# Short scattered records, an accumulating final scatter, and a new order of the four engines' work

**Profile.** How to read it: one execution, slowest core, us unless ns; L and a number is a source line. 1 busy time by engine, 2 the same in 40 slices (tenths; PEclk the granted TensorE clock), 3 DMA queues, 4 the chain that set the end, 5 groups by cost and what they waited for, 6 DMA issues and landing times. The chain is left out here.

```text
span 836.7 us, 16471 instructions
## 1 busy us (share of the span) xinstructions
PE 783.0 (94%) x5261; PEld 699.5 (84%) x5261; DVE 605.3 (72%) x1563; ACT 581.4 (69%) x1080; POOL 298.3 (36%) x335
## 2 busy tenths in 40 slices
PE   8697899999999999999999999999999999999765
PEld 6487798988989898898989898898889889897655
DVE  4776769687776869687676968777685978767371
ACT  3745768686876869686776868687686967677242
POOL 3213425243342515243341524334251533434012
PEclk9889999999999999999999999999999999999888
DMA  5311212212130211213120221212021121313012
GB/s 180 130 51 28 82 28 72 76 46 101 33 113 14 88 45 46 101 33 113 33 88 25 75 71 46 101 33 101 22 85 50 46 101 33 113 26 97 25 39 89
DMA packets 25581, 56.07 MB, mean 67 GB/s; under 512 B 3861, under 2 KB 12629, under 8 KB 25560
## 3 DMA queue, kind: packets, MB, share of 16 engines
q0 software_dynamic: 9920, 32.88, 13.0%
q1 hardware_dynamic: 15640, 22.93, 8.6%
HBM read 26.34 MB, written 29.46 MB: 67 GB/s over the span
## 5 line engine op out<-in xcount | busy, mean ns | idle before, releaser
L405 POOL TENSOR_TENSOR rstd<-arg,neg_half 128x4 f32<-128x4 f32 x48 | 64.6, 1345 | 300.4 <-DVE arg L798 300.4
L586 ACT ACTIVATE act<-ps,early 128x256 f32<-128x256 f32 x128 | 53.5, 469 | 57.6 <-PE ps L281 52.5
L279 PE MATMUL ps<-ys_hi,w_hi 128*128 128x256 f32 x256 | 76.2, 298 | 10.2 <-DVE ys_lo L836 10.2
L787 DVE BATCH_NORM_STATS2 stats<-ps 128x6 f32<-128x256 f32 x64 | 24.4, 423 | 79.5 <-PE ps L281 79.5
L888 DVE TENSOR_TENSOR gate<-ps,gate 128x512 f32<-128x512 f32 x64 | 44.3, 691 | 47.7 <-PE ps L1255 47.3
L428 POOL DMA_INDIRECT by_rank<-rec,slot x64 | 65.9, 1029 | 28.9 <-issue 16.4
L1214 PE MATMUL ps<-w_hi,hid_hi 128*128 128x256 f32 x256 | 72.6, 283 | 3.6 <-DVE hid_lo L841 3.6
L396 POOL DMA_INDIRECT rows<-in_table,ids_now x68 | 67.2, 988 | 19.1 <-issue 18.3
L280 PE MATMUL ps<-w_o_hi,v_or_gated_lo 128*128 128x256 f32 x256 | 73.6, 288 | 0.0
L279 PE MATMUL ps<-w_o_hi,v_or_gated_hi 128*128 128x256 f32 x256 | 73.6, 287 | 0.0
L609 ACT ACTIVATE v_or_gated_hi<-gate 128x512 fp32r<-128x512 f32 x64 | 40.0, 625 | 48.2 <-DVE gate L888 48.2
(11 more groups left out here) (181 smaller groups left out, 2649.8 us busy)
## 6 DMA issues: line engine op xcount, KB each, us to landing
sel<-by_rank SPq DMA_DIRECT2D x16, 514.0 KB, 3.7
out<-rec SPq DMA_DIRECT2D x16, 512.0 KB, 2.9
rec<-in_w_w SPq DMA_DIRECT2D x4, 512.0 KB, 6.9
rows<-in_table,ids_now POOLq DMA_INDIRECT x68, 3.8
by_rank<-rec,slot POOLq DMA_INDIRECT x64
late<-in_late SPq DMA_DIRECT2D x1, 640.0 KB
v<-in_w_v SPq DMA_DIRECT2D x1, 512.0 KB, 3.4
v<-in_w_g SPq DMA_DIRECT2D x1, 512.0 KB, 4.5
```

Of the source, the lines that this page charges most:

```text
L279: eng.matmul(o, lhs[0], rhs[0], start=start, stop=False, skip_group_check=shared)
L405: done(pool.tensor_tensor(rstd[i][:, :], arg[i][:, :], neg_half[:, :], ALU.pow), f"rstd{i}")
L586: done(sc.activation(act[:, g % 2, TOP * (f % 2):TOP * (f % 2) + TOP], ps[:, 5 + 2 * (g % 2), half(f)], ACT.Gelu_apprx_tanh, bias=b_1[:, f ...
```

**Old kernel.**

| | before |
|---|---|
| median of three runs | 836.88 us (836.15 to 838.11) |
| the profiled execution's own time | 838.47 us |
| its span in the profile | 836.7 us |
| busy: TensorE, VectorE, ScalarE, GpSimd | 783.0, 605.3, 581.4, 298.3 us |
| load of `sel` (514 KB), issue to landing | 3.7 us, median |
| store of `base` (512 KB), issue to landing | 2.9 us, median |
| final scatter: one issue on GpSimd; issue to landing | 984 ns; 2.4 us, median |
| mean share of the DMA engines in 400 to 450 us | 0.19 |

**Reference program.**

```python
h = embed(x)                                   # (16, 512, 256), times sqrt(256)
a = layer_norm(h)                              # no gain; then the block's own norm
u = _ln(a, ln1_w, ln1_b)
qk, v, gate = silu(u @ Wqk.T + bqk), silu(u @ Wv.T + bv), silu(u @ Wg.T + bg)
quad_q, lin_q, quad_k, lin_k = rope(qk * gamma + beta)
attn = relu(quad_q @ quad_k.T / 64 + bias) ** 2        # in groups of 64
out = gate * (attn @ v + lin_q @ (lin_k.T @ v / n)) @ Wo.T + bo
h = h + _ln(out, ln2_w, ln2_b)                 # x2 in the kernel
y = layer_norm(h)
scores = y @ w_router
top, idx = top_k(scores, 256)
ffn = gelu(y[idx] @ W1 + b1) @ W2 + b2
return h + y.at[idx].add(sigmoid(top) * ffn)   # h + y is "base" in the kernel
```

**Modification.** The record loses `base` (258 floats instead of 514), and `base` gets a buffer of its own, which `x2` now shares in place of a part of `gate`. The final scatter adds to the output rows (`compute_op=ALU.add`), and `result` only multiplies by the weight. The scatter of records waits for y, token, weight and slot, no longer for base; the token numbers are written ahead of it. SyncE issues the load of `sel` ahead of the store of `base`. ScalarE makes `base` after the kv products. Beside that, the calls in the steps of ScalarE, VectorE and TensorE stand in a new order. The buffers' places (`final` in one buffer with `sel`) follow from it.

```diff
 SLOT_TILES = TOP // P
-WEIGHT, TOKEN = 2 * D, 2 * D + 1
-REC = 2 * D + 2
+WEIGHT, TOKEN = D, D + 1
+REC = D + 2
...
         qk_act = gate[:, 0:2, :]
-        x2 = gate[:, 2:4, :].rearrange("p a (b d) -> p (a b) d", d=D)
         scaled = sb("scaled", [P, 2, SEQ])
...
         y = rec[:, :, 0:D]
-        base = rec[:, :, D:2 * D]
-        sel = sb("sel", [P, SLOT_TILES, REC])
+        base = sb("base", [P, TILES, D])[:, :, :]
+        x2 = base
+        by_slot = sb("by_slot", [P, SLOT_TILES * (REC + D)])
+        sel = by_slot[:, 0:SLOT_TILES * REC].rearrange("p (k n) -> p k n", n=REC)
+        final = by_slot[:, SLOT_TILES * REC:].rearrange("p (k n) -> p k n", n=D)
         junk = sb("junk", [P, SEQ])
...
         raw_g = v[:, 2:4, :]
-        raw_o = sel[:, :, :].rearrange("p k n -> p (k n)")[:, 0:HC * D].rearrange("p (c n) -> p c n", c=HC)
-
-        rec_flat = rec[:, :, :].rearrange("p t n -> p (t n)")
-        rec_half = [rec_flat[:, REC * 2 * i:REC * 2 * i + F] for i in range(2)]
+        raw_o = by_slot[:, 0:HC * D].rearrange("p (c n) -> p c n", c=HC)
+
+        rec_half = [x[:, :, :].rearrange("p t n -> p (t n)")[:, 0:F] for x in (rec, base)]
         raw_1 = [x.rearrange("p (c n) -> p c n", c=1) for x in rec_half]
...
+            load_selected(0)
             store_base(0)
-            load_selected(0)
             with sp.Fori(1, BATCHES) as b:
+                load_selected(b)
                 store_base(b)
-                load_selected(b)
             sp.wait_ge(s_stored, 16 * BATCHES)
...
+            def put_token(b):
+                scattered(pool, b - 1)
+                done(pool.tensor_copy(rec[:, :, TOKEN].bitcast(I32), token_rows[:, bass.ds(b * TILES, TILES)]), "token")
+
             def scatter(b):
-                after(pool, "base", b)
-                after(pool, "slot", b)
-                after(pool, "weight", b)
-                done(pool.tensor_copy(rec[:, :, TOKEN].bitcast(I32), token_rows[:, bass.ds(b * TILES, TILES)]), "token")
-                after_apart(pool, ("token", b, 0))
+                after_apart(pool, ("token", b, 0), ("weight", b, 0), ("y", b, TILES - 1), ("slot", b, 0))
                 for t in range(TILES):
...
                         out, bass.IndirectOffsetOnAxis(ap=sel[:, k, TOKEN:TOKEN + 1].bitcast(mybir.dt.uint32), axis=0),
-                        final[:, k, :], None,
+                        final[:, k, :], None, compute_op=ALU.add,
                     ).then_inc(s_final_put, 16)
...
                     pool.wait_ge(s_bias, 6)
+                if not first:
+                    put_token(b - 1)
                 add_ln2b(b)
...
             root(2, BATCHES - 1)
+            put_token(BATCHES - 1)
             scatter(BATCHES - 1)
...
                 after(sc, "one_plus", b)
-                stored(sc, b - 1)
-                scattered(sc, b - 1)
+                after(sc, "y", b)
                 for t in range(TILES):
...
                     after(sc, "scaled", b)
-                else:
-                    after(sc, "base", b - 1)
                 done(sc.activation(gate[:, e, :], ps[:, e % 2, :], ACT.Silu, bias=b_g[:, e:e + 1]), "gate")
...
-            def take_kv(b):
-                after(sc, "kv_ps", b)
-                after(sc, "out_ps", b - 1)
-                done(sc.activation(kv[0][:, :], ps[:, 3, :], ACT.Copy), "kv_hi")
+            def take_kv(b, i):
+                if i == 0:
+                    after(sc, "kv_ps", b)
+                    after(sc, "out_ps", b - 1)
+                    done(sc.activation(kv[0][:, :], ps[:, 3, :], ACT.Copy), "kv_hi")
+                    return
                 after(sc, "kv_hi", b, 0)
...
                 take_qk(b)
+                take_v(b, (0,))
                 scale_heads(b, 0)
-                take_v(b, (0, 1))
-                v_hi(b, (0, 1))
+                take_v(b, (1,))
+                v_hi(b, (0,))
+                take_v(b, (2,))
+                v_hi(b, (1,))
                 if not first:
...
                         sc.activation(w_1[0][:, c:c + 1, :], raw_1[c], ACT.Copy).then_inc(s_whi, 1)
-                take_v(b, (2, 3))
-                v_hi(b, (2, 3))
+                take_v(b, (3,))
                 take_gate(b, 0)
+                v_hi(b, (2,))
+                v_hi(b, (3,))
+                if not first:
+                    router_tanh(b - 1)
+                take_gate(b, 1)
                 lq_hi(b)
-                take_gate(b, 1)
                 take_lk(b)
-                if not first:
-                    router_tanh(b - 1)
-                    make_base(b - 1)
-                if more:
-                    rows_hi(b + 1, 0)
                 take_gate(b, 2)
...
                 if more:
+                    rows_hi(b + 1, 0)
                     rows_hi(b + 1, 1)
-                take_kv(b)
-                gated_hi(b, 0)
+                take_kv(b, 0)
+                take_kv(b, 1)
                 if more:
...
                     rows_hi(b + 1, 2)
-                gated_hi(b, 1)
-                if not first:
-                    switch_table(ACT.Gelu_apprx_tanh)
+                if not first:
+                    make_base(b - 1)
+                gated_hi(b, 0)
                 if more:
                     rows_hi(b + 1, 3)
+                if not first:
+                    switch_table(ACT.Gelu_apprx_tanh)
+                gated_hi(b, 1)
+                if not first:
+                    take_ys(b - 1)
                 gated_hi(b, 2)
                 if more:
-                    if not first:
-                        take_ys(b - 1)
                     take_h(b + 1, 1)
-                    gated_hi(b, 3)
+                gated_hi(b, 3)
                 if last:
-                    take_ys(b - 1)
-                    gated_hi(b, 3)
                     for g in range(FC // 2):
...
                         sc.activation(w_2[0][:, bass.ts(i, FC // 2), :], raw_2[i], ACT.Copy).then_inc(s_whi, 1)
+                make_z(b + 1, 0)
                 if not first:
                     gelu(b - 1, 0)
+                    gelu(b - 1, 1)
+                zT_hi(b + 1, 0)
+                if not first:
                     hid_hi(b - 1, 0)
-                    gelu(b - 1, 1)
-                make_z(b + 1, 0)
-                if not first:
+                make_z(b + 1, 1)
+                if not first:
+                    gelu(b - 1, 2)
                     hid_hi(b - 1, 1)
-                zT_hi(b + 1, 0)
-                if not first:
-                    gelu(b - 1, 2)
+                zT_hi(b + 1, 1)
+                if not first:
                     hid_hi(b - 1, 2)
-                make_z(b + 1, 1)
-                zT_hi(b + 1, 1)
-                if not first:
                     gelu(b - 1, 3)
...
                 for k in range(SLOT_TILES):
-                    done(ve.scalar_tensor_tensor(final[:, k, :], ps[:, 6, half(k)], sel[:, k, WEIGHT:WEIGHT + 1],
-                                                 sel[:, k, D:2 * D], ALU.mult, ALU.add), "final")
+                    done(ve.tensor_scalar(final[:, k, :], ps[:, 6, half(k)], sel[:, k, WEIGHT:WEIGHT + 1], None,
+                                          ALU.mult), "final")
...
-            def tail2(b, p, pairs=1):
+            def tail2_x(b, p):
                 after(ve, "rstd1", b)
                 after(ve, "h_plus", b)
-                for t in range(2 * p, 2 * p + 2 * pairs):
-                    done(ve.scalar_tensor_tensor(x2[:, t, :], ps[:, 3 + t // 2, half(t)], mv[1][:, t, 0:1], ln2w_all,
+                if p == 0:
+                    stored(ve, b - 1)
+                for t in (2 * p, 2 * p + 1):
+                    done(ve.scalar_tensor_tensor(x2[:, t, :], ps[:, 3 + p, half(t)], mv[1][:, t, 0:1], ln2w_all,
                                                  ALU.subtract, ALU.mult), "t2")
-                for t in range(2 * p, 2 * p + 2 * pairs):
+
+            def tail2_h(b, p):
+                for t in (2 * p, 2 * p + 1):
                     after(ve, "t2", b, t)
...
                                                  ALU.mult, ALU.add), "h2")
-                for q in range(p, p + pairs):
-                    after(ve, "h2", b, 2 * q + 1)
-                    normal_stats(2, b, q, lambda t: x2[:, t, :])
-                    if q == 1:
-                        root_arg(2, b, 1.0, EPS)
-
-            def scores(b, p):
+
+            def tail2_stats(b, p):
+                after(ve, "h2", b, 2 * p + 1)
+                normal_stats(2, b, p, lambda t: x2[:, t, :])
+                if p == 1:
+                    root_arg(2, b, 1.0, EPS)
+
+            def tail2(b, p):
+                tail2_x(b, p)
+                tail2_h(b, p)
+                tail2_stats(b, p)
+
+            def scores(b, ts):
                 after(ve, "tanh", b - 1)
-                for t in (2 * p, 2 * p + 1):
+                for t in ts:
                     after(ve, "y", b, t)
...
                 split_v(b, (0,))
```

(130 more changed lines are left out.)

**Outcome.** The kernel now needs 1.6% less time.

The changed kernel took 824.59 us (median of four runs, 822.79 to 827.93), the kernel before 837.5 us beside it (836.15 to 841.61). The ratio is 0.9842, 95% interval 0.9817 to 0.9868. The prediction was 834.5 us with a range of 830.5 to 838: the direction was right, the gain was 12.9 us where 2.4 us had been forecast.

The account below looks back on a forecast made before the run. TensorE was taken as the bound, busy 49.2 us of every 50 in the middle. Terms: 836.9 - 2 (middle) - 2 + 0.6 (last step) + 1 (end) = 834.5 us, range 830.5 to 838.

Parts of the forecast that it names:

- the 0.8 us: Middle: with TensorE busy 49.2 us of every 50, an order change can win at most 0.8 us there.
- The term of the middle: Middle: the wait for the low half of the gathered rows (4.3 us) mostly goes, transposes standing earlier: about 2 us.
- In the middle the lighter transfers buy nothing: Middle: the selected rows are already there in time, so lighter transfers gain nothing.
- falls where ScalarE waits for the gated blocks: ScalarE: the 2.07 us bypass pass falls into its wait for the gated blocks, 2.5 us in the last step.
- both terms: Last step: 2 us back on the wait for the selected rows; 0.6 us lost because their low half comes later.
- the 0.78 us behind it: Last step: the time behind the token copy, expected to leave the chain with it, part of the 2 us back.
- 1 us put in for the accumulating scatter without a row: End: the final scatter becomes an accumulating one, its cost shown by no row: 1 us added.

Follow-up runs that it names:

- The record and DMA part alone: Kernel before with short record, base in its own buffer, accumulating scatter, token numbers ahead, load ahead of store, all engines' old orders: 835.17 us, ratio 0.997.
- the plain-scatter kernel: Changed kernel with a final scatter that writes instead of adding, leaving out the sum with base: 822.47 us, ratio 0.9821 to the kernel before.

**Why the gain was five times the forecast.**

A step is the work on one sequence (16 in all), read on TensorE from one first qk product to the next; the middle is steps 2 to 14. The forecast was 2.4 us of gain: 2 in the middle, 2 less 0.6 in the last step, minus 1 at the end. Measured were 12.9 us. The main cause: the new order on VectorE makes two low halves earlier, on which TensorE waited in each step of the middle. Those two moves alone, made in the kernel before, took it from 837.13 to 831.0 us.

**The direction, and TensorE as the bound: right; the 0.8 us in part by luck.** The prediction saw TensorE busy 49.2 of 50 us and allowed an order change at most 0.8 us in a step. The step shrank by 0.79 us, so that figure, times 13 steps, would have been a better forecast than the sum made of single waits. But it was no ceiling: over one whole step TensorE's idle time fell only from 0.81 to 0.42 us, and the other half of the gain came out of its busy time (47.01 to 46.56 us for the same products). The rows show how: a product's row lasts 0.40 us where the next can start after 0.23 us, so a gap hides for 0.17 us under the row ahead of it. The Trainium skill, "Perfetto Trace Analysis", section "Identifying the Most-Contended Engine", says that the matmul busy share is a poor measure of how near TensorE is to its limit, since pipelined instructions look smaller in the trace, and that the weight loads' busy share is a better one. This case agrees: over that step (47.82 us before, 46.98 us after, 1.8% less) the matmul share rose by 0.8% of itself (98.3 to 99.1% of the time), the weight loads' by 1.5% (88.6 to 89.9%).

**The term of the middle: mis-sized, 2 us against 11 us (steps 2 to 14 took 622.0 us before and 611.0 us after). This step failed, and it is the main cause of the result.** The prediction took the listed wait for the low half of the gathered rows (4.3 us over 16 times), expected most of it to go, and put down 2 us for it. Three things were wrong:

- It gave as the reason that the transposes of the gathered rows stand earlier on TensorE. With these where they were, the move on VectorE alone took this list entry from 4.4 to 1.4 us.
- The wait cost twice what its row said. From the eight attention products to the embedding product behind them it took 1.29 us with a listed wait of 0.24 us, and 0.81 us without one: the row of the eight lasts 1.05 us, and the list counts only what lies behind it.
- A second wait stood in the list of matmul waits with 0.3 us, once, and recurred in 13 steps. In front of the kv products the starts stood 0.53 us apart where 0.23 us is the pitch; the releaser, the low half of lk (the linear keys) on VectorE, was named by the weight loads, with 8.2 us over 14 times. The prediction did not count it.

That these two waits carry most of the middle was shown in the kernel before: with only the low half of lk made ahead of weight and slot on VectorE, the step fell from 47.77 to 47.40 us and the time to 0.9957 of before; with the low half of the third tile of rows moved up as well, to 47.20 us and 0.9921. Two moves on one engine give 0.57 of the 0.79 us, with no record or DMA touched.

**"In the middle the lighter transfers buy nothing": right only with the old orders.** The record and DMA part alone left the ordinary step at 47.73 us. It took away the one late load of the kernel before (step 11, 48.77 us, where TensorE waited 0.70 us for the selected rows), and brought 2.0 us in all (ratio 0.997). The selected rows were "already there in time" by only some 0.7 us, though. With the two moves on VectorE and the third tile's embedding products moved back, and the load as before, TensorE met the load in each step: the transposes of the selected rows began 3.65 to 3.77 us after its issue, with 3.6 to 3.7 us to land, and 0.27 us behind their pitch. That is what parts that kernel's step of 47.25 us from the 46.98 us of the changed one, whose load lands in 2.8 us and has 1.2 us to spare. So the lighter, earlier load is worth up to 0.27 us a step once the other waits are gone. This is read from the traces; no run has those moves together with the lighter load and nothing else.

**What the prediction did not see: the base pass gates the new order.** It wrote that the pass of 2.07 us "falls where ScalarE waits for the gated blocks", as something harmless. Its place is what makes the new order possible. With the new orders of all engines, but base still ahead of the third gate, as the old buffer demands, the kernel took 850.38 us, 1.4% more than before: TensorE waited 1.5 us in each of 14 steps for the third gate, which stood behind that pass. So the two halves of the change do not add up: alone they bring -2 us and +12 us, together -12.9 us. With the new orders, the record part is worth some 26 us (850.38 against 824.59 us) and not 2 us; by the list of waits 21.0 of them are this wait for the gate, but base's place was not changed by itself.

**The last step: both terms right in sign, one by another path.** The wait for the selected rows shrank from 3.1 to 1.8 us where about 2 us were to come back, and the wait behind it grew by 0.6 us, as forecast, because ScalarE now splits those rows ahead of two gated blocks. The prediction had the token copy and the 0.78 us behind it leave the chain. The copy did, the pause did not (in the changed kernel, in the last step): GpSimd begins the scatter 0.94 us after the slot is ready, where it was 1.10 us.

```profile
751.34 0.50 DVE L952 CAST slot<-rank 128x4 int32<-128x4 f32 x1
...
752.78 1.55 POOL L428 DMA_INDIRECT by_rank<-rec,slot  x1 [0.98 <-DVE slot L952]
```

From the slot to the transposes of the selected rows it is 10.8 instead of 12.7 us all the same: the load is issued 1.3 us sooner behind the last scatter's issue and lands 0.9 us sooner. Up to TensorE's last product the last step and the feed-forward behind it took 76.6 us against 80.4 us. The two waits account for 0.7 us of that; the rest was not traced, and with the old records and only lk made earlier the same stretch took 78.3 us, so some of it is no property of the records.

**The end: 1 us put in for the accumulating scatter without a row, 2.1 us measured.** From the start of TensorE's last product to the end it is 11.4 us; with a scatter that writes instead of adding it is 9.3 us, the same as in the kernel before (836.7 - 827.3 = 9.4 us). The chain that ended last (start us, us, what), in the changed kernel, shows how the scatter of sequence 14 holds up the load and the store of sequence 15 behind it in SyncE's queue:

```profile
803.44 3.88 DMA out<-by_slot
...
807.34 0.36 SPq L363
...
807.99 3.42 DMA out<-base
811.41 0.07 issue
811.48 0.19 POOL pool_probe L438
```

TensorE was done at 809.9 us, the weighted result at 811.0 us, and GpSimd waited for the store of base until 811.4 us. A store issued ahead of that load was not tried with the adding scatter.

**What stays open.** Which of the remaining moves of the order matter beside the two on VectorE: moving the third tile's embedding products as well brought nothing by itself (830.71 against 831.0 us). And of the 3.2 us that the profiled execution gained in steps 0 and 1, most is no property of the change: the plain-scatter kernel, with the same code there, took 96.8 us for them at a granted clock of 0.91, the changed kernel 94.1 us at 0.94, the kernel before 97.3 us at 0.90. Why the clock stood low for longer in some executions was not examined.

**What to carry to other kernels.**

Price a recurring gap by the distance between the starts of two products, against their pitch elsewhere, and read the weight loads' releasers beside the matmuls': here the list of matmul waits named 0.24 of the 0.79 us that a step lost. Where an engine is near its limit, multiply the small empty time of one step by the steps, and ask of each gap which low-priority work stands ahead of its releaser; two moves on VectorE gave half of the gain (6.1 of 12.9 us). Ask also how much time a transfer that is in time today has to spare: here it was some 0.7 us, and the moves on VectorE used it up. Before a new order is tried alone, look at which buffer's reuse forces a long pass ahead of it: with base still tied to the gate's buffer the same order cost 1.4%.

**What the runs showed of the hardware that was not expected.**

- A final scatter that adds instead of writing took 1.6 us an issue on GpSimd against 0.98 us, and 4.0 us to land against 2.4 us, for the same 256 KB in two issues.
- The weight of the kernel before, an operation of 4 elements in each partition, took 0.755 us (median) in the middle but 0.17 us where GpSimd was idle. In the middle it ended at 430.22 us, just as GpSimd's pass over h_plus (2.40 us from 427.78, so until 430.18) ended. In the changed kernel the first small operation in that place is the slot (median 0.41 us), and it too ended with h_plus (422.84 and 422.81 us), while the weight behind it took 0.16 us. With only lk made ahead of the weight, the weight started later and took 0.42 us, again to the end of h_plus (381.22 and 381.19 us). lk, which reads PSUM and SBUF, ran its 0.42 us beside h_plus unhindered in the changed kernel (from 422.10 us). This is read from coincidence in the traces, no run isolated it. The Trainium skill, "SBUF — State Buffer", section "SBUF: two separate sides", states that VectorE and GpSimd share a port pair, which a GpSimd operation or a VectorE operation in a 2-port mode (or with two inputs in SBUF) holds for its whole instruction, while the other fully blocks; the traces agree with that, though no row names the mode. Part of lk's lateness in the kernel before was this 0.6 us, and lk ahead of it escapes it.
